# Experts stage: the gate's exponential, normalisation and transposition set later in each half round, and the first two expert steps among the chain of norms

## The reference, cut to the part of the change

The program computes two transformer layers over 2 x 1024 tokens of 128 channels. The change lies in the last stage, a mixture of four experts applied in four rounds, and in the two layer norms ahead of it.

## Time and profile before

| what | us |
|---|---|
| kernel before, median of three runs | 1886.59 |
| the profiled execution: its own time | 1882.3 |
| the profiled execution: span | 1880.5 |
| TensorE busy in the span | 1586.4 (84%) |
| VectorE busy | 1358.6 (72%) |
| ScalarE busy | 1189.8 (63%) |
| GpSimd busy | 601.9 (32%) |
| stretch 1520 to 1540 us: TensorE busy, granted clock | 14.06, 0.89 |
| stretch 1820 to 1870 us: TensorE busy, granted clock | 50.00, 1.00 |

### The profile page before, as it was taken

The page is one execution under the profiler, slowest core; times in us unless marked ns, Lnnn a source line. Parts: engine busy times, 40 slices in busy tenths (PEclk is TensorE's granted clock), DMA queues, the critical chain, the costliest instruction groups (busy, mean ns, idle before and its releaser), DMA issues. The chain is left out here.

```text
span 1880.5 us, 29298 instructions
## 1 busy us (share of the span) xinstructions
PE 1586.4 (84%) x11008; PEld 869.1 (46%) x11008; DVE 1358.6 (72%) x1954; ACT 1189.8 (63%) x2305; POOL 601.9 (32%) x492
## 2 busy tenths in 40 slices
PE   6489999996689886898774999999967988898888
PEld 4112222222466653666540233333326777777676
DVE  3799999991777357773446999999816767767766
ACT  2338888885477633776341777777744766766666
POOL 0840000000577423774003122222223344444434
PEclk8769999998699986999885899999977999999999
DMA  2230001001011000110003211110020111111111
GB/s 71 63 123 18 18 18 30 6 1 49 23 35 30 21 20 24 33 32 22 1 6 102 86 30 28 23 21 5 6 73 1 58 39 41 40 40 40 40 40 51
DMA packets 66620, 66.04 MB, mean 35 GB/s; under 512 B 38920, under 2 KB 42632, under 8 KB 65968
## 3 DMA queue, kind: packets, MB, share of 16 engines
q1 hardware_dynamic: 65840, 61.94, 12.1%
q10 hardware_dynamic: 576, 2.16, 0.3%
q0 software_dynamic: 64, 0.07, 0.0%
HBM read 40.85 MB, written 14.81 MB: 30 GB/s over the span
## 5 line engine op out<-in xcount | busy, mean ns | idle before, releaser
L817 ACT ACTIVATE att_probs<-psum 128x512 f32<-128x512 f32 x1024 | 535.2, 604 | 201.8 <-PE psum L745 201.2
L828 DVE TENSOR_REDUCE att_neg_max<-psum 128x1 f32<-128x1024 f32 x512 | 600.6, 1218 | 44.8 <-PE psum L716 39.0
L716 PE MATMUL psum<-att_k_op,att_q_op 48*128 48x512 bf16 x1024 | 350.3, 408 | 55.9 <-DMA att_k_op<-qk_parts 34.4
L745 PE MATMUL psum<-att_q_op,att_k_op 50*128 50x512 bf16 x1024 | 313.5, 387 | 19.8 <-ACT att_probs L817 19.8
L1938 ACT ACTIVATE moe_hidden<-psum,moe_b 128x512 f32<-128x512 f32 x256 | 165.8, 691 | 101.1 <-PE psum L76 101.0
L763 PE MATMUL psum<-att_probs,att_v 128*32 128x512 f32 (+2 forms) x1664 | 203.8, 559 | 2.9 <-ACT att_sums L809 2.8
L745 PEld LDWEIGHTS psum<-att_q_op,att_k_op 50*128 50x128 bf16 x1024 | 78.1, 94 | 252.1 <-ACT att_probs L817 188.9
L904 POOL TENSOR_TENSOR att_diag<-att_probs,att_triangle 128x512 f32<-128x512 f32 x64 | 82.0, 1281 | 271.5 <-PE psum L766 176.7
L1980 POOL TENSOR_TENSOR moe_hidden_low<-moe_hidden,moe_hidden_high 128x512 fp32r<-128x512 f32 x64 | 90.6, 1415 | 243.1 <-ACT moe_hidden_high L1944 243.1
L716 PEld LDWEIGHTS psum<-att_k_op,att_q_op 48*128 48x128 bf16 x1024 | 72.4, 95 | 180.0 <-DVE att_neg_max L828 120.0
L69 DVE TENSOR_TENSOR moe_hidden_low<-moe_hidden,moe_hidden_high 128x512 fp32r<-128x512 f32 x192 | 131.8, 722 | 17.3 <-ACT moe_hidden_high L1944 17.1
(11 more groups left out here) (239 smaller groups left out, 2900.1 us busy)
## 6 DMA issues: line engine op xcount, KB each, us to landing
moe_spread_weights<-gate_rows SPq DMA_DIRECT2D x64, 256.0 KB, 3.1
wl_v_shift<-wl_v SPq DMA_DIRECT2D x62, 128.0 KB, 2.2
att_q_op<-qk_parts SPq DMA_DIRECT2D x32, 192.0 KB, 3.2
att_k_op<-qk_parts SPq DMA_DIRECT2D x32, 192.0 KB, 4.2
qk_parts<-att_hi SPq DMA_DIRECT2D x12, 256.0 KB
qk_parts<-att_hi SPq DMA_DIRECT2D x12, 192.0 KB
qk_parts<-att_mid SPq DMA_DIRECT2D x8, 256.0 KB
moe_w<-in_moe_w SPq DMA_DIRECT2D x2, 1024.0 KB, 7.4
```

Source lines behind the costliest of these rows:

```text
L716: mm = pe.matmul(buf[:, half * CHUNK:(half + 1) * CHUNK], q_op[it % RING][at_rows(p, MAX_ROW), j, t * P:(t + 1) * P], k_op[it % RING][at_r ...
L745: pe.matmul(st_bank[e % 3], k_op[it % RING][at_rows(p, MAX_ROW + 2), j, t * P:(t + 1) * P], q_op[it % RING][at_rows(p, MAX_ROW + 2), j, ha ...
L817: act.activation(probs[:, g % PB, h, :], st_bank[e % 3], ACT.Exp, scale=scale).then_inc(exp_done, 1)
L828: dve.tensor_reduce(neg[:, t, p, j:j + 1], ring[e % 2], AX.X, ALU.max, negate=True).then_inc(ring_free, 1)
```

```diff
@@ -1819,7 +1819,7 @@
                     if n == 0:
                         pe.wait_ge(w_split, 2)
                     if n < 3:
-                        pe.wait_ge(n4.scaled, CHUNKS)
+                        pe.wait_ge(n4.scaled, (1, 2, 4)[n])
                     else:
                         pe.wait_ge(weighted, n - 2)
                     for f in range(FF_TILES):
@@ -1880,14 +1880,17 @@
                         n3.average(pe, c)
                     if i == 4:
                         up(0)
+                    if i == 5:
+                        up(1)
                     if i == 6:
+                        down(0)
                         gate_logits(0)
-                for n in range(STEPS):
+                for n in range(1, STEPS):
                     if n + 1 < STEPS:
                         up(n + 1)
-                    if n == 0:
+                    if n == 1:
                         turn_weights(0)
-                    g = gate_after(n - 3)
+                    g = gate_after(n - 5)
                     if g:
                         turn_weights(g)
                     down(n)
@@ -1902,6 +1905,22 @@
                     if g >= 2:
                         act.wait_ge(rows_stored, 16 * (g - 1))
                     act.activation(rows[:, g % 2, :], k.psum[0:W_ROWS, 6, 0:P], ACT.Copy).then_inc(rows_done, 1)
+
+                def activate(n):
+                    e = n % EXPERTS
+                    if n >= 2:
+                        act.wait_ge(low_done, LOWS * (n - 1))
+                        act.wait_ge(low_last, n - 1)
+                    for f in range(FF_TILES):
+                        act.wait_ge(up_done, FF_TILES * n + f + 1)
+                        act.activation(hidden[:, n % 2, f, :], k.psum[:, f, :], ACT.Gelu_apprx_tanh,
+                                       bias=b1[:, e, f:f + 1]).then_inc(gelu_done, 1)
+                    if n >= 2:
+                        act.wait_ge(down_done, n - 1)
+                    for f in range(1, FF_TILES):
+                        act.wait_ge(gelu_done, FF_TILES * n + f + 1)
+                        act.activation(hidden_high[:, n % 2, f, :], hidden[:, n % 2, f, :], ACT.Copy)\
+                           .then_inc(high_rest, 1)
 
                 def gate_exp(g):
                     act.wait_ge(shifted, g + 1)
@@ -1926,29 +1945,20 @@
                     c = chunk_in(i, 1)
                     if c is not None:
                         n3.root(act, c)
+                    if i == 4:
+                        act.wait_ge(small_loaded, 16 * 4)
+                        activate(0)
+                    if i == 6:
+                        activate(1)
                 gate_exp(0)
-                act.wait_ge(small_loaded, 16 * 4)
-                for n in range(STEPS):
-                    e = n % EXPERTS
-                    if n >= 2:
-                        act.wait_ge(low_done, LOWS * (n - 1))
-                        act.wait_ge(low_last, n - 1)
-                    for f in range(FF_TILES):
-                        act.wait_ge(up_done, FF_TILES * n + f + 1)
-                        act.activation(hidden[:, n % 2, f, :], k.psum[:, f, :], ACT.Gelu_apprx_tanh,
-                                       bias=b1[:, e, f:f + 1]).then_inc(gelu_done, 1)
-                    if n >= 2:
-                        act.wait_ge(down_done, n - 1)
-                    for f in range(1, FF_TILES):
-                        act.wait_ge(gelu_done, FF_TILES * n + f + 1)
-                        act.activation(hidden_high[:, n % 2, f, :], hidden[:, n % 2, f, :], ACT.Copy)\
-                           .then_inc(high_rest, 1)
-                    if n == 0:
+                for n in range(2, STEPS):
+                    activate(n)
+                    if n == 2:
                         take_rows(0)
-                    g = gate_after(n - 4)
+                    g = gate_after(n - 6)
                     if g:
                         take_rows(g)
-                    g = gate_after(n - 2)
+                    g = gate_after(n - 3)
                     if g:
                         gate_exp(g)
 
@@ -1960,6 +1970,12 @@
                     if n % EXPERTS:
                         pool.wait_ge(added, n)
                     pool.tensor_tensor(cur[:, at], cur[:, at], term[:, n % 2, :], ALU.add).then_inc(added, 1)
+
+                def lower_last(n):
+                    f = LOWS
+                    pool.wait_ge(high_rest, LOWS * (n + 1))
+                    pool.tensor_tensor(hidden_low[:, n % 2, f, :], hidden[:, n % 2, f, :],
+                                       hidden_high[:, n % 2, f, :].bitcast(F32), ALU.subtract).then_inc(low_last, 1)
 
                 pool.memset(square[:, :], 0.0).then_inc(cleared, 1)
                 pool.wait_ge(weights_loaded, 16 * 2)
@@ -1973,14 +1989,12 @@
                     if c == 0:
                         pool.wait_ge(w2_split, 1)
                         low_part(pool, w2_low[:, :, :, :], w2[:, :, :, :], w2_high[:, :, :, :]).then_inc(w_split, 1)
-                for n in range(STEPS + 2):
+                    if c in (1, 2):
+                        lower_last(c - 1)
+                for n in range(2, STEPS + 2):
                     if n < STEPS:
-                        f = LOWS
-                        pool.wait_ge(high_rest, LOWS * (n + 1))
-                        pool.tensor_tensor(hidden_low[:, n % 2, f, :], hidden[:, n % 2, f, :],
-                                           hidden_high[:, n % 2, f, :].bitcast(F32), ALU.subtract).then_inc(low_last, 1)
-                    if n >= 2:
-                        add_term(n - 2)
+                        lower_last(n)
+                    add_term(n - 2)
 
             @block.vector
             def _(dve):
@@ -2125,14 +2139,18 @@
                     c = chunk_in(i, 0)
                     if c is not None:
                         add_head(c)
-                shift_logits(0)
-                for d in range(1, EXPERTS):
-                    rank_logits(0, d)
-                keep_two(0)
+                    if i == 5:
+                        cast_first(0)
+                        lower_hidden(0)
+                    if i == 6:
+                        shift_logits(0)
+                        for d in range(1, EXPERTS):
+                            rank_logits(0, d)
+                        keep_two(0)
+                        cast_first(1)
+                        lower_hidden(1)
                 normalise(0)
-                cast_first(0)
-                lower_hidden(0)
-                for i in range(STEPS + 1):
+                for i in range(1, STEPS + 1):
                     if i + 1 < STEPS:
                         cast_first(i + 1)
                     if i:
@@ -2154,6 +2172,8 @@
                         rank_logits(g, 2)
                         rank_logits(g, 3)
                         keep_two(g)
+                    g = gate_after(i - 3)
+                    if g:
                         normalise(g)
                 finish(CHUNKS - 1)
 
```

## The result

The kernel after takes 1843.01 us (median of four runs, 1838.44 to 1846.47). The ratio to the kernel before is 0.9765, with a 95% interval of 0.9737 to 0.9794. Its profiled execution took 1846.47 us, with a span of 1844.7 us. A fourth execution of the kernel before, at 2073.42 us, counts as slow and is in neither its median nor the ratio.

A forecast was written before the change was run, and what follows sets the result against it. Each 54.79 us half round was about 46.5 us of TensorE's own work and 8.3 us lost, mostly one wait. Seven gates gaining 42 to 56 us and the head 0 to 5 us; likeliest 52 us less, 1834 us, within 1821 to 1856.

The forecast's parts named there:

- the head: Start of the experts stage: two steps moved among the layer norms fill gaps, net 0 to 5 us gained.
- the gates: Experts stage: seven gates gain 6 to 8 us each, 42 to 56 us in all.
- TensorE's wait of 5.5 us: Before the weights' transposition, TensorE waits for VectorE to write them: 36.9 us in seven gates, 5.5 us at the longest.
- slow matmuls: After the transposition wait, matmuls take 0.43 us instead of 0.23 for a while, about 3 us per half round.
- ScalarE's 2.70 us wait before the exponential: At a gate, ScalarE waits 2.70 us for VectorE's shifted logits, delaying the next Gelu and feeding TensorE's wait.
- VectorE's crowded steps: At each gate, VectorE's split and ranking may keep 1 to 2 us of the gain.
- TensorE's own work: Eight steps of a half round: 192 split matmuls, the logits and the turn, about 46.5 us at full clock.
- The strongest way to a slower time: Late rows hold VectorE at every half round's first weighing, head 5 us longer: 1892 us; chance of slower 0.03.
- gaps that would be filled: At the head, moving two steps among the norms fills gaps there; no separate size given.
- two more table loads: At the head, Gelu between the norms' square roots asks for two more loads of 1.28 us on ScalarE.
- VectorE's wait for the first spread weights: At the head, the first half round's rows leave ScalarE only behind step 2; VectorE may wait some microseconds.

## Why the prediction was right, and where it was not

The prediction put the kernel at 1834 us, between 1821 and 1856; it takes 1843.01 us. The main cause was as predicted, and one term of the sum, the head, had the wrong sign. Its 52 us is about the middle of what it gave the gates (42 to 56 us) plus the middle of what it gave the head (0 to 5 us). The gates came out as said; the head cost about 11 us instead, and the time lies inside the range because the range is 35 us wide. Of the 43.6 us between the two medians the experts' stage shows 38.7 us in the profiled executions (487.0 to 448.3 us); the rest is not traced to anything in the stage.

**The main cause: three moves in the half rounds, 54.8 to 47.0 us for eight steps.** With them alone, the head as before, the kernel takes 1828.73 us, 0.9704 of before (0.9687 to 0.9722), and the experts' stage, from its first load to the end, falls from 487.0 to 437.2 us. The prediction expected 42 to 56 us from seven gates; 49.8 us of the stage lie inside that, as do the 51.5 us gained from the second row of logits on, 7.4 us a gate. It also expected the gain in two parts, TensorE's wait of 5.5 us and about 3 us of slow matmuls behind it. The trace has 5.3 us less idle time in a half round and 2.5 us less busy time at a granted clock of 1.00 instead of 0.94.

**The wait before the transposition was not the whole of it.** The prediction took that wait for most of the loss and ScalarE's 2.70 us wait before the exponential for a delay that feeds it. With the transposition alone moved, eight steps still took 50.7 to 53.0 us and the kernel 1860.39 us, since TensorE then waited, up to 1.8 us at a time, for low parts that VectorE made only behind the ranking and the normalisation, 18.4 us in all. With the normalisation moved as well it was 48.8 us and these waits 9.1 us, and with the exponential 47.0 us and 3.8 us. The other way round, exponential and normalisation moved without the transposition made the kernel slower (1897.93 us, ratio 1.0078), because TensorE waited up to 8.3 us for weights that came later still. So the parts do not add: the transposition alone gained 1.4%, the other two alone lost 0.8%, and all three together gain 3.0%.

**VectorE's crowded steps kept less than thought.** The prediction held back 1 to 2 us per gate for them. Eight steps ended at 47.0 us, 0.5 us above the 46.5 us that it had summed for TensorE's own work.

**The weights did come in time.** The strongest way to a slower time was that rows that land too late hold VectorE at every half round's first weighing. In each of the five half rounds between the third and the last row of logits TensorE's idle time is 0.63 us, and VectorE waits for such a row once in the whole stage, in the first half round.

**The step that failed: the head, put at 0 to 5 us gained.** The head alone made the kernel 0.56% slower (1896.73 us, ratio 1.0056, interval 1.0037 to 1.0075), and the whole change is 14 us slower than the half rounds alone, 11.1 us of it in the stage (448.3 against 437.2 us). The prediction counted gaps that would be filled, two more table loads (there are three, 20 in the stage against 17) and some microseconds of VectorE's wait for the first spread weights. What it did not count is the order on ScalarE and VectorE. The timeline of the kernel after, at the head (start, us, instruction, idle before it and what ended that):

```profile
1439.07 1.28 ACT L1916 ACT_TABLE_LOAD   x1 [3.22 <-PE psum L76]
1440.37 2.42 ACT L1916 ACTIVATE moe_hidden<-psum,moe_b 128x512 f32<-128x512 f32 x4
1442.66 1.68 ACT L1922 ACTIVATE moe_hidden_high<-moe_hidden 128x512 fp32r<-128x512 f32 x3
...
1444.83 0.64 ACT L1634 ACTIVATE moe_square<-moe_centred_x 128x512 f32<-128x512 f32 x1
...
1446.09 1.28 ACT L1646 ACT_TABLE_LOAD   x1
...
1461.58 0.19 DVE L2075 TENSOR_TENSOR moe_logit<-psum,moe_bg 128x32 f32<-128x32 f32 x1 [5.69 <-PE psum L1848]
...
1466.75 0.74 DVE L1663 SCALAR_TENSOR_TENSOR moe_centred_x<-moe_centred_x,mod,psum 128x512 f32<-128x512 f32 x1
...
1467.53 0.72 ACT L1668 ACTIVATE moe_cur<-moe_centred_x,mod 128x512 f32<-128x512 f32 x1 [6.56 <-DVE moe_centred_x L1663]
1468.26 1.28 ACT L1927 ACT_TABLE_LOAD   x1
1469.56 0.23 ACT L1927 ACTIVATE moe_exp<-moe_exp 128x32 f32<-128x32 f32 x1
1469.80 1.28 ACT L1916 ACT_TABLE_LOAD   x1
...
1470.83 0.64 PE L1854 MATMUL psum<-ident,moe_weight 128*32 128x128 f32 x2 [6.42 <-DVE moe_weight L2104]
1471.10 2.42 ACT L1916 ACTIVATE moe_hidden<-psum,moe_b 128x512 f32<-128x512 f32 x4
...
1480.30 0.75 DVE L2052 SCALAR_TENSOR_TENSOR moe_term<-psum,moe_b,moe_spread_weights 128x512 f32<-128x512 f32 x1 [7.98 <-DMA moe_spread_weights<-gate_rows]
```

ScalarE stands 3.22 us for step 0's `up`, then does load, Gelu and high parts, 5.3 us, and only then the norm's next square, for which TensorE waits 4.5 us. VectorE stands 5.69 us for the first logits, with the rescaling of the last chunk behind it; the exponential stands behind that chunk's shift on ScalarE, and TensorE waits 6.42 us for the weights. The rows then leave ScalarE behind step 2, and VectorE stands 7.98 us for the first spread weights. The whole is 8.0 us more from the first matmul of step 0's `up` to the second row of logits (38.2 us, against 30.2 in each of five kernels with the head as before), and 3.2 us more in the first half round (49.1 against 45.9 with the half rounds alone). The table loads are the smaller part: with the identity in place of Gelu in steps 0 and 1, which spares the three, 37.0 us were left in one execution, 6.8 us more than 30.2. The waits and their order are seen in the trace; that another order at the head would gain was not tried.

The Trainium skill, "ScalarE: Activation LUTs", section "What ACT_TABLE_LOAD costs", gives 1283 ns for a load and another 1380 ns for a drain at each switch. The load agrees (1.28 us in every row here); of a drain this trace shows nothing: the exponential ends at 1469.79, the load for the next Gelu starts at 1469.80 and that Gelu at 1471.10, so the whole switch is 1.31 us where the page's sum is 2.66 us, and the measured one counts here.

## What to carry to other kernels

Where engines run in program order, look for the instruction that stands ahead of work it has nothing to do with, and ask how late its result is really needed: here the transposition could go two steps later and VectorE still had the weights in time, since they are first used seven steps after their logits (the prediction says eight). Move the consumer first and then the producers behind it; the producers moved alone made the kernel slower (1897.93 us), and the consumer alone (1860.39 us) passed part of the wait on to the next thing that the same producer makes. Work set into the gaps of another chain is paid for on every engine that it visits, so count its place in each engine's order, not only in the order of the engine with the gap.

## What the runs showed of the hardware

VectorE got busier while the kernel got faster. The low parts on VectorE are the same 192 instructions in both kernels; the costliest groups of the two pages, before and after (busy us, mean ns of one, idle before):

```profile
L69 DVE TENSOR_TENSOR moe_hidden_low<-moe_hidden,moe_hidden_high 128x512 fp32r<-128x512 f32 x192 | 131.8, 722 | 17.3 <-ACT moe_hidden_high L1944 17.1
```

```profile
L69 DVE TENSOR_TENSOR moe_hidden_low<-moe_hidden,moe_hidden_high 128x512 fp32r<-128x512 f32 x192 | 203.9, 1110 | 5.3 <-ACT moe_hidden_high L1922 5.2
```

The timeline of the kernel after shows three of them in 4.05 us beside two instructions of GpSimd; one that starts at 1530.08 us, with GpSimd idle, takes 0.68 us:

```profile
1530.08 0.68 DVE L69 TENSOR_TENSOR moe_hidden_low<-moe_hidden,moe_hidden_high 128x512 fp32r<-128x512 f32 x1
...
1537.89 1.28 POOL L1977 TENSOR_TENSOR moe_hidden_low<-moe_hidden,moe_hidden_high 128x512 fp32r<-128x512 f32 x1 [2.63 <-ACT moe_hidden_high L1922]
1537.98 4.05 DVE L69 TENSOR_TENSOR moe_hidden_low<-moe_hidden,moe_hidden_high 128x512 fp32r<-128x512 f32 x3
...
1539.13 1.75 POOL L1972 TENSOR_TENSOR moe_cur<-moe_cur,moe_term 128x512 f32<-128x512 f32 x1
```

With the waits gone, the two engines' work falls into the same stretch here, and VectorE is busy for 43.91 of the 47.00 us of a half round, where it was 38.57 of 54.80. It does not yet set the time, with TensorE idle for 0.63 us, but little of its time is free. The Trainium skill, "SBUF — State Buffer", section "SBUF: two separate sides", says that VectorE's instructions with two inputs in that memory and GpSimd's that read it share a pair of ports as an exclusive lock, held for the whole instruction. The trace agrees as far as it goes: these are instructions of that kind, and the longer times stand beside GpSimd's work. No run here moved GpSimd's part away.
